# Smaller edge groups for building a count matrix: two destinations and one 128-edge chunk per group

## What was changed

Groups have two destinations and one chunk of 128 edges: 1563 chunks in place of 1250, in 13 tiles of 125 groups in place of 5, and a key has 50 columns in place of 125. The unit of the loop is a superblock of 250 destinations (125 chunks); VectorE builds the selection tiles in batches of 20 chunks (the last of 26 slots), TensorE and ScalarE work in units of ten chunks. GpSimd computes the product with the low weight part in every second batch. The turned blocks have two PSUM banks, and so have the products. The three fields of an edge lie beside each other in one input, so that one gather per tile brings them all. Of the counts that find the starts, VectorE makes eight and ScalarE five (two and three before). The diff, cut to its core:

```diff
-    GD = 5
-    NG = N // GD
-    GT = NG // P
+    GD = 2
+    GT = -(-N // (GD * P))
     ROWE = 32
-    WIN = 256
-    WC = WIN // 128
+    WIN = 128
     NROW = (E - WIN) // ROWE + 1
-    UG = 5
-    UC = UG * WC
     LOW = 128
-    GW = 256
     KW = H * GD
-    UNITS = P // (UG * GD)
+    GW = 2 * KW
+    GC = P + 1
+    BG = 5
+    UG = 2 * BG
+    HG = 20
+    KEYMAX = 26
...
-        keys = tile([128, 4, NG * WC], F16)
-        iota_lo = tile([128, LOW, WC], F16)
-        iota_key = tile([128, KW, WC], F16)
+        keys = tile([128, 4, GT * GC], F16)
+        iota_lo = tile([128, LOW, 2], F16)
+        iota_key = tile([128, KW, 2], F16)
         build_at = at[0]
-        win_i = [tile([P, GT, WIN], I32) for _ in range(2)]
-        win_w = tile([P, GT, WIN])
+        win = tile([P, GT, WIN, 3], I32)
...
-        hot = [[tile([128, UG, LOW, WC], F16), tile([128, 3, UG, KW, WC], F16)] for _ in range(2)]
+        hot = [[tile([128, KEYMAX // 2, LOW, 2], F16), tile([128, 3, KEYMAX // 2, KW, 2], F16)] for _ in range(2)]
         c_stage = [tile([128, H, P], U8) for _ in range(2)]
 
-        strip = [[tile([P, H, P]), x3[:, :, 0:P]],
-                 [hidden[0:P, k, :].rearrange("p (h l) -> p h l", l=P) for k in range(2)]]
+        strip = [tile([P, H, 2 * P]), hidden[0:P, :, :].rearrange("p k (h l) -> p (k h l)", l=P).rearrange("p (h l) -> p h l", l=2 * P)]
...
+        def groups_of(blocks):
+            return P if blocks == 2 else -(-P // GD)
+
+        def units_of(blocks):
+            return -(-groups_of(blocks) // UG)
+
+        def batches_of(blocks):
+
+            n = groups_of(blocks)
+            k = n // HG
+            return [(HG * b, HG) for b in range(k - 1)] + [(HG * (k - 1), -(-(n - HG * (k - 1)) // 2) * 2)]
+
+        UNITS = units_of(2)
+        BATCHES = len(batches_of(2))
+
+        def turn_slots(blocks):
+
+            return {int((groups_of(blocks) - 2) * t / TURNS) + 1: t for t in range(TURNS)}
+
+        def turns_in(blocks, u):
+            return [t for g, t in sorted(turn_slots(blocks).items()) if g // UG == u]
+
+        def product_slots(blocks):
+
+            return {g: (t - 3) // 2 for g, t in turn_slots(blocks).items() if t > 2 and t % 2}
+
+        def adds_in(blocks, b):
+
+            last = len(batches_of(blocks)) - 1
+            return [k for g, k in sorted(product_slots(blocks).items()) if min(last, (g + 6) // HG) == b]
...
+        def unit_banks(qp, u):
+            return 2 * ((qp + u) % 2)
...
-        TILE_ORDER = [2, 0, 3, 1, 4]
-        ACT_TILES = [2, 3, 4]
-        assert sorted(TILE_ORDER) == list(range(GT)) and E // ROWE == N
+        START_SETS = [(0, 4), (4, 8), (8, GT)]
+        ACT_TILES = list(range(8, GT))
+        TURN_SETS = [(t, min(GT, t + 4)) for t in range(0, GT, 4)]
+        KEY_TURNS = 4 * len(TURN_SETS)
...
-            def windows(t, to, frm, landed):
-
-                nc.gpsimd.indirect_dma_start(out=to[:, t, :], out_offset=None, in_=frm.rearrange("(e k) -> e k", k=1),
-                                             in_offset=bass.IndirectOffsetOnAxis(start_i[:, t:t + 1], 0)
-                                             ).then_inc(landed, 16)
-            for n, t in enumerate(TILE_ORDER):
+            for n, (t0, t1) in enumerate(START_SETS):
                 pool.wait_ge(starts_ready, n + 1)
-                windows(t, win_i[0], src, windows_in)
-                windows(t, win_i[1], dst, windows_in)
-            for t in range(GT):
-                windows(t, win_w, edge_weight, weights_in)
+                for t in range(t0, t1):
+
+                    nc.gpsimd.indirect_dma_start(out=win[:, t].rearrange("p w k -> p (w k)"), out_offset=None,
+                                                 in_=edges.rearrange("e (k a) -> (e k) a", a=1),
+                                                 in_offset=bass.IndirectOffsetOnAxis(start_i[:, t:t + 1], 0)
+                                                 ).then_inc(windows_in, 16)
...
+                def body(p, qp, blocks):
+                    for b, (g0, n) in enumerate(batches_of(blocks)):
+                        if b % 2:
+                            m = n // 2
+                            pool.wait_ge(key_ready, p * BATCHES + (b + 1))
+                            kk = hot[1][1]
+                            cols = keys[:, 3, bass.ds(p * GC + g0, n)].rearrange("p (j c) -> p j c", c=2)
+                            nc.gpsimd.tensor_tensor(kk[:, 2, 0:m], kk[:, 0, 0:m],
+                                                    cols.unsqueeze(2).broadcast_to([128, m, KW, 2]), ALU.mult).then_inc(low_ready, 1)
+                each_pair(pool, body)
...
-                for t in range(GT):
+                for t0, t1 in TURN_SETS:
                     wait(pe, turned_out, n - 7)
-                    for h in range(WC):
-                        last = nc.tensor.transpose(acc[:, n % 8, h * P:(h + 1) * P], v[:, t, h * 128:(h + 1) * 128],
-                                                   ident[0:P, 0:P])
+                    for t in range(t0, t1):
+                        last = nc.tensor.transpose(acc[:, n % 8, (t - t0) * P:(t - t0 + 1) * P], v[:, t, :], ident[0:P, 0:P])
...
+            def turn_step(p, qp, t, n):
+
+                pe.wait_ge(unit_out, p * UNITS + (units_of(1) if last_block(p) else (UNITS // 2 + 1, UNITS)[t % 2]))
+
+                wait(pe, wblk_ready, n - 1)
+                w = t % 2
+                bank = 4 + (t // 2 if last_block(p) else t) % 2
                 for j, h in enumerate(BLOCKS[t // 2]):
-                    last = nc.tensor.transpose(acc[0:P, bank, j * P:(j + 1) * P], strip[qp][t % 2][:, h, :], ident[0:P, 0:P])
+                    last = nc.tensor.transpose(acc[0:P, bank, j * P:(j + 1) * P], strip[qp][:, h, w * P:(w + 1) * P], ident[0:P, 0:P])
                 last.then_inc(wt_done, 1)
...
+                    if g in batch_at:
+                        b = batch_at[g]
+                        pe.wait_ge(hot_ready, p * BATCHES + (b + 1))
+                        if b % 2:
+                            pe.wait_ge(low_ready, p * (BATCHES // 2) + (b // 2 + 1))
+                        lo, kk = hot[b % 2]
+                        g0 = g
                     if j == 0:
-                        U = p * (2 * UNITS) + u
-                        pe.wait_ge(hot_ready, U + 1)
-                        wait(pe, unit_out, U - 1)
-                    lo, kk = hot[up]
-                    bank, o = 3 * up + j // 2, j % 2 * GW
-                    both_out = acc[:, bank, o:o + 2 * KW].rearrange("p (a k) -> p a k", a=2)
-                    for c in range(WC):
-                        nc.tensor.matmul(both_out, lo[:, j, :, c], kk[:, 0:2, j, :, c], start=(c == 0), stop=(c == WC - 1),
-                                         skip_group_check=True)
-                        last = nc.tensor.matmul(acc[:, bank, o + KW:o + 2 * KW], lo[:, j, :, c], kk[:, 2, j, :, c],
-                                                start=False, stop=(c == WC - 1), skip_group_check=True)
-                    if j == UG - 1:
+                        if not first or u > 1:
+                            pe.wait_ge(unit_out, p * UNITS + (u - 1))
+                    bank, o = unit_banks(qp, u) + j // BG, j % BG * GW
+                    jj, c = divmod(g - g0, 2)
+                    nc.tensor.matmul(acc[:, bank, o:o + GW], lo[:, jj, :, c],
+                                     kk[:, 0:2, jj, :, c].rearrange("p w (l h) -> p l w h", h=H), start=True, stop=True,
+                                     skip_group_check=True)
+                    last = nc.tensor.matmul(acc[:, bank, o:o + GW].rearrange("p (l w h) -> p l w h", w=2, h=H)[:, :, 1, :],
+                                            lo[:, jj, :, c], kk[:, 2, jj, :, c].rearrange("p (l h) -> p l h", h=H),
+                                            start=False, stop=True, skip_group_check=True)
+                    if j == UG - 1 or g == ng - 1:
                         last.then_inc(unit_mm, 1)
...
+                    act.wait_ge(unit_mm, p * UNITS + (u + 1))
+                    bank, d0 = unit_banks(qp, u), u * UG * GD
+                    nd = min(UG * GD, blocks * P - d0)
+                    nb = -(-nd // (BG * GD))
+                    bd = nd // nb
+
+                    def counted_and_summed(w, b0, b1, x0, x1):
+                        return acc[0:P, bank + b0:bank + b1, 0:BG * GW].rearrange("p b (x w h) -> p w h b x", w=2, h=H)[:, w, :, :, x0:x1]
+
+                    nc.scalar.activation(strip[qp][:, :, d0:d0 + nd].rearrange("p h (b x) -> p h b x", x=bd),
+                                         counted_and_summed(1, 0, nb, 0, bd), ACT.Copy, scale=1.0 / WS_)
+                    if d0 < P < d0 + nd and blocks == 2:
+                        cuts = [(0, P - d0, 0, 1, 0, P - d0), (1, bd - (P - d0), 0, 1, P - d0, bd), (1, bd, 1, 2, 0, bd)]
+                    else:
+                        cuts = [(d0 // P, nd, 0, nb, 0, bd)]
```

(177 more changed lines are left out.)

72 lines of the change are left out of this document (22 added, 50 removed).

## What the kernel has to compute

```python
support = x @ weight
out0 = segment_sum(support[dst] * edge_weight[:, None], src, num_segments=3125)   # layer 0
x = layernorm(x + out0 + bias)
...
agg = segment_sum(x[src], dst, num_segments=3125)      # layers 1 and 2, divided by the degree
...
e = exp(leaky_relu(s_src[src] + s_dst[dst]))           # layer 3, normalised per src
h_prime = segment_sum(e[:, None] * h[dst], src, num_segments=3125)
```

## Where the time went without the edit

| What | Value |
|---|---|
| Profiled execution, its own time | 1124.4 us (span 1122.6 us) |
| TensorE matmul busy, whole span | 925.0 us (82%) |
| VectorE busy, whole span | 810.1 us (72%) |
| ScalarE busy, whole span | 432.8 us (39%) |
| GpSimd busy, whole span | 30.0 us (3%) |
| First selection tile (L1208) starts at | 74.59 us |
| 110.4 to 146.6 us: TensorE, VectorE, ScalarE busy | 34.42, 32.93, 19.27 us of 36.2 |
| L699 and L701 matmuls, mean of one | 276 and 220 ns |

### One profiled run, no edit

The page is one execution under the profiler, slowest core; times in us unless marked ns, Lnnn a source line. Parts: engine busy times, 40 slices in busy tenths (PEclk is TensorE's granted clock), DMA queues, the critical chain, the costliest instruction groups (busy, mean ns, idle before and its releaser), DMA issues.

```text
span 1122.6 us, 18657 instructions
## 1 busy us (share of the span) xinstructions
PE 925.0 (82%) x6652; PEld 675.3 (60%) x6652; DVE 810.1 (72%) x1455; ACT 432.8 (39%) x683; POOL 30.0 (3%) x28
## 2 busy tenths in 40 slices
PE   2057999999999999998879979999799999999340
PEld 1046677677776776776444444454569988888330
DVE  3489899899989998989560161012769979799883
ACT  1335555455555555454320040011254444444151
POOL 1620000000000000000000000000000000000000
PEclk9569999999999999999989989999889999999755
DMA  3300000000000000000324233300001111111001
GB/s 114 78 11 34 18 35 18 34 17 33 17 33 17 33 17 33 31 19 17 113 87 162 72 116 115 129 21 1 0 12 52 47 49 48 46 46 41 1 0 57
DMA packets 36897, 51.11 MB, mean 46 GB/s; under 512 B 5967, under 2 KB 26297, under 8 KB 36722
## 3 DMA queue, kind: packets, MB, share of 16 engines
q1 hardware_dynamic: 34930, 48.55, 13.3%
q0 software_dynamic: 1920, 1.94, 0.7%
HBM read 38.84 MB, written 11.61 MB: 45 GB/s over the span
## 4 chain that ended last, share of the span: by engine, by line
issue 43%; PE 33%; DVE 19%; ACT 1%; DVEq 1%; POOL 1%; DMA 1%; POOLq 0%; ACTq 0%; SPq 0%
PE acc L678 9%; PE acc L699 7%; PE acc L617 6%; PE acc L667 5%; DVE arena L1211 4%; PE acc L701 4%; DVE arena L1212 3%; DVE arena L1208 2%; DVE arena L1209 1%; DVE aggT L1228 1%; DVE stats L1064 1%; PE acc L640 1%; DVE x L1433 1%; POOL arena L505 1%; ACT yT L904 1%
## 5 line engine op out<-in xcount | busy, mean ns | idle before, releaser
L699 PE MATMUL acc<-arena 128*128 128x250 f16 x1250 | 238.5, 276 | 34.1 <-DVE arena L1212 25.3
L701 PE MATMUL acc<-arena 128*128 128x125 f16 x1250 | 225.6, 220 | 0.0
L810 PE MATMUL acc<-arena 125*125 (+1 forms) x1250 | 162.2, 280 | 10.1 <-DVE arena L1405 8.4
L699 PEld LDWEIGHTS acc<-arena 128*128 128x128 f16 x1250 | 122.4, 98 | 77.7 <-DVE arena L1212 32.0
L810 PEld LDWEIGHTS acc<-arena 125*125 125x125 f32 x1250 | 145.0, 187 | 21.1 <-issue 15.1
L678 PE MATMUL acc<-arena 125*128 125x500 f32 (+1 forms) x350 | 148.9, 547 | 3.6 <-DVE aggT L1228 2.3
L922 ACT COPY arena<-acc 125x500 f32<-125x500 f32 (+1 forms) x175 | 93.5, 535 | 127.4 <-PE acc L667 126.8
L701 PEld LDWEIGHTS acc<-arena 128*128 128x128 f16 x1250 | 122.1, 98 | 24.4 <-issue 23.5
L617 PE MATMUL acc<-arena 125*128 125x500 fp8e4 (+1 forms) x700 | 133.5, 351 | 0.1
L996 ACT ACTIVATE arena<-aggT,x 125x1000 f32<-125x1000 f32 (+1 forms) x75 | 94.0, 1258 | 97.5 <-DVE arena L1405 97.5
L1208 DVE TENSOR_TENSOR arena<-arena 128x1250 f16<-128x1250 f16 x125 | 101.0, 808 | 32.8 <-PE acc L701 29.8
(11 more groups left out here) (202 smaller groups left out, 909.5 us busy)
## 6 DMA issues: line engine op xcount, KB each, us to landing
arena<-counts SPq DMA_DIRECT2D x12, 1562.5 KB, 6.7
counts<-arena SPq DMA_DIRECT2D x25, 390.6 KB, 2.9
arena<-counts SPq DMA_DIRECT2D x50, 125.0 KB, 2.1
arena<-counts SPq DMA_DIRECT2D x25, 140.6 KB, 2.2
x<-in_x SPq DMA_DIRECT2D x1, 1562.5 KB
arena<-in_x SPq DMA_DIRECT2D x25, 62.5 KB
normT<-inverse_degrees SPq DMA_DIRECT2D x1, 1562.5 KB, 6.6
out_x<-x SPq DMA_DIRECT2D x1, 1562.5 KB
```

What stands on the lines that cost most here:

```text
L699: nc.tensor.matmul(both_out, lo[:, j, :, c], kk[:, 0:2, j, :, c], start=(c == 0), stop=(c == WC - 1), skip_group_check=True)
L701: last = nc.tensor.matmul(acc[:, bank, o + KW:o + 2 * KW], lo[:, j, :, c], kk[:, 2, j, :, c], start=False, stop=(c == WC - 1), skip_group_ ...
L810: last = nc.tensor.matmul(acc[0:P, a, o * (D + 1):(o + 1) * (D + 1)], e3[ph % 2][:, c:c + P], hN[:, bass.ds(b, 1), 0:D + 1].rearrange("p a ...
```

## On the chip

New time over old: 0.9447, so faster.

The kernel after takes 1061.76 us, the median of 1061.18 to 1063.09 us in four runs, against 1124.74 us before in the same comparison: a ratio of 0.9447, with a 95% interval of 0.9429 to 0.9464. That is 63 us faster, where 8 us had been forecast. The profiled execution has a span of 1059.3 us.

A forecast was written before the change was run, and what follows sets the result against it. The prediction took TensorE and VectorE as running nearly level in building the count matrix and the first layer's sums. 1124.6 us minus 41 over 12.5 pairs plus 33 at the start gave 1117 us, range 1098 to 1142.

The forecast's parts named there:

- the size of a short matmul: Count-matrix stage, TensorE: shorter matmuls stay at 0.05 to 0.06 us, so 250 at 0.06 cost 15 us a pair, not 17.
- Idle time: Count-matrix stage: some idle time goes too, within the expected 3.3 us less a pair, to 33.2 us.
- VectorE stops being a limit: Selection tiles: VectorE's columns fall from about 50,300 to 31,700 a pair, about 10 us less, so it no longer limits.
- The start: Before the first selection tile: edges arrive 23 us later, their arithmetic takes 9 to 10 us more; together 33 us added.
- GpSimd as a danger: Selection tiles: GpSimd's product delays TensorE 1.3 us in three batches a pair, giving 1165 us; chance of any slower result 0.29.

## Review

### Why the prediction was wrong

**The main cause.** The change made the kernel 63 us faster because it relieves TensorE and VectorE together in the stage that builds the count matrix, which both had paced. The two matmuls of a chunk of 128 edges hold TensorE for 0.08 us in place of 0.17, and VectorE's work on the selection tiles falls below TensorE's. A pair of blocks (250 destinations, 12.5 such pairs in all) went from 36.7 to 29.4 us, and the stage from 481.0 to 388.2 us, while the start before it became 28.6 us longer. With 50 key columns for 125 in the kernel before, the rest left out, the cut on TensorE alone gained 9 us, on VectorE alone 29 us, and on both together 77 us. The 9 us are that few in part because TensorE's granted clock fell, to a mean of 0.90 in a pair, once it waited for VectorE; from the pairs before the clock fell, that cut is worth an estimated 35 us, and the two still add up to less than 77.

**The step that failed: the size of a short matmul.** The prediction took the 0.05 to 0.06 us of a 125-column matmul for a floor, about as long as one weight load (no row gave the rate of loads; their records are 0.10 us long), and so gave 250 matmuls 0.06 us each, 15 us in a pair in place of 17. After the change the next start follows 0.05 us behind a matmul of 100 columns and 0.03 us behind one of 50, which makes 10 us in a pair. There was no floor at 0.05 us; the time went with the columns: 0.12 us for 250, 0.05 to 0.06 for 125, 0.05 for 100, 0.03 for 50. The 5 us of this term, over 12.5 pairs, are 62 us. Against that, less idle time went than the forecast had put in (below), some 9 us, and the start came out 4 us shorter than forecast; together that is about the 55 us by which 1117 missed the measured 1062. The other way round, with the 100-column matmul of each chunk issued twice, so that a chunk took 0.13 us, the new kernel took 1129.9 us, 68 us more: about 52 us of them are the longer slots, and 16 us are four stops, with a stretch at half clock behind each, at the start of a loop body that is now fetched again on each pass.

The Trainium skill, "TensorE: Matmul & The Clock Gate", section "Back-to-back issue gap", gives 81 ns for each matmul of 128 columns in a stream of loads and matmuls. By that page 250 matmuls would be an estimated 20 us a pair; here 125 columns took 50 to 60 ns, and 50 columns 30 ns, so the measurement decides against it. The section "Weight-path perf modes — Fast Weight Load (FWL) and DoubleRow" of that page of the Trainium skill says that weights of 128 columns that are not FP32 are loaded by a faster path. The loads here are such, and two loads with two matmuls in 0.08 us fit that; no run here turned it off.

**Idle time: right in direction, half its size.** The prediction expected some idle time of TensorE to go as well, 1.3 us of a pair by its sum (36.5 - 2 - 33.2). It went from 2.1 to 1.5 us.

**VectorE stops being a limit: right in the main.** The prediction gave it 10 us less work in a pair. It was busy for 33.3 of 36.75 us and shows 27.6 of 29.4 us after, of which 5.5 us are waiting for GpSimd, so the work itself fell by 11 us. With all products on VectorE and GpSimd idle it has 24.2 of 28.7 us. In the new kernel TensorE still waits for it, for 1.0 us of a pair. It was also more of a limit before than the prediction made of it: with its columns alone cut, TensorE was busy without a gap, at 34.3 us a pair.

**The start: right.** The prediction had more counts and one late gather per tile in front of the first selection tile, and one more pass with more columns in the arithmetic: 33 us were forecast, 28.6 measured. The windows of edges were there at 73.6 us in place of the forecast 75.4. VectorE began its counts at 27.3 us and not at 29.6; in the traces of the other kernels with the new start it was 27.7 to 28.6, with the old one 29.2 to 29.6, and why is open. The forecast's 29 us for eight counts of 3.5 us, which are 28, holds with the small operations behind each four of them: measured 29.2. From the windows to the first tile it took 29.6 us, 7.1 more than before, where 9 to 10 were forecast.

**GpSimd as a danger: right in direction, not in size.** The prediction's way to the slower side was that GpSimd's product is late or takes SBUF from VectorE, so that TensorE waits 1.3 us in three batches of each pair. GpSimd does hold VectorE up: an operation of 1300 columns on VectorE took 2.99 us in place of 0.83 while GpSimd multiplied. But TensorE's waits behind that operation come to 1.0 us a pair, not 3.9. With GpSimd's products moved to VectorE the kernel takes 1047.28 us, 14.5 us less. This part of the change is a loss; the rest of the change carries it. The Trainium skill, "SBUF — State Buffer", section "🔬 SBUF: two separate sides", says that GpSimd and VectorE share a pair of ports which one of them holds for a whole instruction. The trace agrees: the two operations ended one after the other, at 302.0 and 302.7 us.

**The second PSUM banks were left out of the sum.** They do not make the gain: the old kernel with both engines cut reached 29.8 us a pair with one bank each for turned blocks and products. It idled for 3.6 us of a pair, where the new kernel idles for 1.5; how much of those 2 us the banks save was not measured. But with batches of 20 chunks they are needed: with the waits of single banks the new kernel took 1132.13 us, 70 us more, since a product then waits until VectorE has built a whole batch and added the product before it.

### What to carry to other kernels

When two engines are both near the limit, a test that relieves one of them shows less than its share, and the gains do not add up: here 9 and 29 us apart, 77 together. Look at the granted clock before such a test is read: here it took most of the gain of the faster TensorE. Read how long a matmul holds TensorE from the distance of starts, and do not take the shortest one that the trace has for a floor, least of all when its columns explain its length. When the unit of work of one engine is made longer, look for what another engine waits for at the end of it, and give that a second buffer.

### What the runs showed of the hardware

- With 128 x 128 weights of 16 bits, each matmul with a load of its own, the next matmul started 0.05 us behind one of 100 columns and 0.03 us behind one of 50, though each load's own record is 0.10 us. Before, it was 0.12 us behind 250 columns and 0.05 to 0.06 us behind 125.
- TensorE's granted clock fell to 0.5 at waits of about 2 us: in the new kernel with the waits of single banks, after a wait of 2.05 us the next four product records took 3.51 us in place of 1.84. In the kernel before with TensorE's columns alone cut it fell at or soon behind waits of 1.6 to 1.9 us, and a pair of blocks had a mean clock of 0.90 where the longer matmuls had 1.00.
- 250 more matmuls in the body of a loop over two pairs (about 920 with their loads, against 670) made the kernel fetch instructions again on every pass: 72 transfers in place of 31, and a stop of TensorE of 2.5 to 2.7 us at the loop's start. With the shorter body no transfer of that queue started between 218 and 468 us.
